# Raw k and v of the two last pairs copied out of PSUM, first norms ahead of the loop, roots a step earlier, zeros on TensorE

### Which function is being tuned?

```python
mod = (silu(c) @ wmod).reshape(2, 6, 1, 256)           # shifts, scales, gates
h = layernorm(x) * (1 + ca) + sa
# attention on h:
xn = layernorm(h) * g_norm
q = xn @ Wq; k, v = split(xn @ Wkv)                    # 16 heads of q, one of k and v
q = l2norm(16 * q) * 4; k = l2norm(k) * 4
out = softmax(q @ k.T) @ v @ Wout
x = x + ga * layernorm(out, g_out)
h = layernorm(x) * (1 + cb) + sb
x = x + gb * moe(h)                                    # 8 experts of width 176, top 2
```

### What was edited?

For pairs 2 and 3 ScalarE copies raw k and v from the bank of `kv` to `kvn` right after the squares, which frees the bank; VectorE then scales `kvn` in place, with a semaphore of its own (`late_scaled`). The squares go to a tile of their own. The jobs are listed anew: `xt2`, `kv2`, `sq2` and the first norm of pair 2 (`first2`) stand ahead of scores(0), `first3` ahead of the loop, `xt3` and `kv3` in step 0; `<p2` and `<p3` end in steps 1 and 3 where they ended in steps 2 and 4, and the two roots are begun one or two steps earlier; `qp10` and `qp11` move to steps 1 and 2, `qs10` and `qs11` on ScalarE to steps 5 and 6. TensorE starts before the rows of silu are ready and multiplies a tile of zeros, 128x512, ten times in its start list (`zero`), into the bank of `qp01`. GpSimd fills that tile.

```diff
@@ -48,8 +48,8 @@
 JOB_BANKS = (
-    "mods:O0 modh:O1 wm:S11 xt0:S10 qp00:X qp01:Y kv0:O0 xt1:O1 qt00:S00 kv1:X qt01:S01 kt0:S10 "
-    "kt1:O1 qp10:Y xt2:Y qp11:X kv2:Y kt2:Y xt3:X kv3:Y kt3:Y qt10:X qt11:X mod1:Y mod2:Y "
+    "mods:O0 modh:O1 wm:S11 xt0:S10 qp00:X qp01:Y kv0:O0 xt1:O1 kv1:X qt00:S00 xt2:S11 qt01:S01 kv2:Y kt0:S10 "
+    "xt3:O0 kt1:O1 kv3:Y qp10:X kt2:Y qp11:X kt3:Y qt10:X qt11:X mod1:Y mod2:Y "
     "qp20:X qp21:Y z0:Y qt20:X wo00:Y qt21:X wo01:Y wo02:Y wo03:Y "
     "qp30:X qp31:Y z1:Y qt30:X wo10:Y qt31:X wo11:Y wo12:Y wo13:Y "
     "z2:Y wo20:Y ht0:X wo21:Y lg0:X wo22:Y wo23:Y "
@@ -77,20 +77,20 @@
-ROOTS = ["a0", "a1", "q00", "q01", "p0", "a2", "p1", "p2", "p3", "c0", "d0", "c1", "d1"]
+ROOTS = ["a0", "a1", "a2", "q00", "q01", "p0", "p1", "p2", "p3", "c0", "d0", "c1", "d1"]
 POOL_ROOTS = ["q10", "q11", "q20", "q21", "q30", "q31"]
 WIDEST = KT - TILES
-PE_START = ["mods", "modh", "wm", "xt0", "qp00", "qp01", "kv0", "xt1", "qt00", "kv1", "qt01", "kt0"]
-ACT_START = ["mods", "wkg", "modh", "xt0", "qp00", "qp01", "qs00", "sq0", "xt1", "qt00", "qt01", "kt0", "sq1", "v0"]
-DVE_START = [">a0", "<a0", "first0a", "st1", ">a1", "first0b", "own", "wkc", "<a1", "first1", "st2", ">q00", "st3", "<q00", ">q01",
-             "var1", "<q01", ">p0", ">a2", "qs01", "qt00", "<p0", "ks0", "qt01", "kt0", ">p1", "vl0", "<a2", "<p1", "ks1", "kt1"]
-PE_AT = {0: ["kt1", "qp10"], 1: ["xt2", "qp11", "kv2"], 2: ["kt2"], 3: ["xt3", "kv3"], 4: ["kt3"], 5: ["qt10"], 6: ["qt11", "mod1"], 7: ["mod2"]}
-ACT_AT = {0: ["kt1", "v1", "qp10"], 1: ["xt2", "qp11"], 2: ["sq2"], 3: ["kt2", "v2", "xt3"], 4: ["sq3", "qs10"], 5: ["kt3", "v3", "qs11"],
-          6: ["qt10", "qt11"], 7: ["mod1", "mod2"], 27: ["ht0"], 29: ["ex0"]}
-DVE_BETWEEN = {2: [">p2"], 4: [">p3"]}
-DVE_AT = {0: ["vl1", "first2"], 1: ["var2"], 2: ["<p2", "ks2", "fn6", "kt2", "fn7", "vl2"], 3: ["var3"], 4: ["<p3", "ks3", "kt3", "vl3"],
+PE_START = ["zero", "zero", "zero", "mods", "modh", "zero", "zero", "zero", "wm", "zero", "zero", "zero", "xt0", "zero",
+            "qp00", "qp01", "kv0", "xt1", "kv1", "qt00", "xt2", "qt01", "kv2", "kt0"]
+ACT_START = ["mods", "wkg", "modh", "xt0", "qp00", "qp01", "sq0", "xt1", "qs00", "qt00", "xt2", "sq1", "qt01", "kt0", "sq2", "v0"]
+DVE_START = [">a0", "<a0", "first0a", "st1", ">a1", "first0b", "own", "wkc", "<a1", "first1", "st2", "st3", ">a2", ">q00", "var1", "<a2",
+             "<q00", ">q01", "first2", "<q01", ">p0", "qs01", "qt00", "<p0", "ks0", "qt01", "kt0", ">p1", "vl0", "first3", "<p1", "ks1"]
+PE_AT = {0: ["xt3", "kt1", "kv3"], 1: ["qp10"], 2: ["kt2", "qp11"], 4: ["kt3"], 5: ["qt10"], 6: ["qt11", "mod1"], 7: ["mod2"]}
+ACT_AT = {0: ["xt3", "kt1"], 1: ["v1", "sq3"], 2: ["qp10"], 3: ["kt2", "v2", "qp11"], 5: ["kt3", "v3", "qs10"],
+          6: ["qs11", "qt10", "qt11"], 7: ["mod1", "mod2"], 27: ["ht0"], 29: ["ex0"]}
+DVE_AT = {0: ["kt1", "var2", ">p2"], 1: ["<p2", "ks2", "vl1"], 2: ["var3", ">p3", "kt2", "vl2"], 3: ["<p3", "ks3"], 4: ["kt3", "vl3"],
           6: ["qt10", "qt11"], 14: ["rows1"], 15: ["rows2"],
           23: [">c0"], 24: ["<c0", "x0", ">d0"], 25: ["<d0", "m0"], 28: ["lg0"], 29: ["rw0"]}
@@ -331,6 +333,7 @@
             nc.gpsimd.memset(pool_c[:, :], -0.5).then_inc(constants, 1)
             nc.gpsimd.memset(ones[:, :], 1.0).then_inc(constants, 1)
             nc.gpsimd.memset(average[:, :], 1.0 / D).then_inc(constants, 1)
+            nc.gpsimd.memset(blank[:, :], 0.0).then_inc(blank_ready, 1)
             pool.wait_ge(constants, 3)
             links = [0]
@@ -362,12 +365,12 @@
                 pool.wait_ge(half(f"qp{g}{c}"), nth_half(f"qp{g}{c}"))
                 inverse_root(q_ss[:, c, :], eps_q[:, tile_of(g), :], f"q{g}{c}")
-            for name in ("a0", "a1", "q00", "q01", "p0", "a2", "p1", "p2"):
+            for name in ("a0", "a1", "a2", "q00", "q01", "p0", "p1", "p2"):
                 power(name)
             pool.wait_ge(variance_ready, 1)
             query_norm(1, 0)
+            power("p3")
             query_norm(1, 1)
-            power("p3")
             for g in range(2, GROUPS):
                 query_norm(g, 0)
                 query_norm(g, 1)
@@ -398,13 +401,17 @@
                 act_e.wait_ge(ready(job), nth(job))
                 src = place(job).rearrange("p (t h d) -> p t h d", t=2, h=2)
                 for i in range(2):
-
-                    ins = nc.scalar.activation(kvn[:, 2 * p + i, 0, :], src[:, i, 0, :], ACT.Square, accum_out=k_ss[:, p, i:i + 1])
+                    ins = nc.scalar.activation(k_squares[:, p, i, :], src[:, i, 0, :], ACT.Square, accum_out=k_ss[:, p, i:i + 1])
                 ins.then_inc(half(job), 1)
+                if p > 1:
+                    nc.scalar.copy(kvn[:, 2 * p:2 * p + 2, :, :].rearrange("p t h d -> p (t h d)"), place(job)).then_inc(free(job), 1)
             def value_high(p):
-                act_e.wait_ge(free(f"kv{p}"), nth(f"kv{p}"))
+                if p > 1:
+                    act_e.wait_ge(late_scaled, p - 1)
+                else:
+                    act_e.wait_ge(free(f"kv{p}"), nth(f"kv{p}"))
                 nc.scalar.copy(v[:, HI, 2 * p:2 * p + 2, :], kvn[:, 2 * p:2 * p + 2, 1, :]).then_inc(v_high, 1)
             def high_part(job, dst):
@@ -672,8 +679,12 @@
             def keys_and_values(p):
                 job = f"kv{p}"
-                nc.vector.tensor_tensor(kvn[:, 2 * p:2 * p + 2, :, :].rearrange("p t h d -> p (t h) d"), place(job).rearrange("p (r d) -> p r d", d=DH),
-                                        root_of(f"p{p}").unsqueeze(2).broadcast_to([P, 4, DH]), ALU.mult).then_inc(free(job), 1)
+                rows = kvn[:, 2 * p:2 * p + 2, :, :].rearrange("p t h d -> p (t h) d")
+                if p > 1:
+                    dve.wait_ge(free(job), nth(job))
+                src = rows if p > 1 else place(job).rearrange("p (r d) -> p r d", d=DH)
+                nc.vector.tensor_tensor(rows, src, root_of(f"p{p}").unsqueeze(2).broadcast_to([P, 4, DH]),
+                                        ALU.mult).then_inc(late_scaled if p > 1 else free(job), 1)
             def query_scale(g, c):
                 job = f"qp{g}{c}"
@@ -843,8 +854,6 @@
                     dve.wait_ge(pv_done, t - 1)
                 nc.vector.tensor_tensor(plo[:, t % 2, :], p32[:, t % 3, :], phi[:, t % 3, :], ALU.subtract).then_inc(plo_ready, 1)
-                for job in DVE_BETWEEN.get(t, []):
-                    other(job)
                 if j:
                     total = psums[:, g % 2, :]
                     if j == 1 and g >= 2:
@@ -868,6 +877,7 @@
             def mod_rows(job):
                 c, row, rows = {"mods": (0, 0, 1), "modh": (1, 1, 1), "mod1": (2, 2, 2), "mod2": (3, 4, 2)}[job]
+                pe.wait_ge(silu_ready, 1)
                 pe.wait_ge(dma_mod[c], 16)
                 take(job)
                 for k in range(KC):
@@ -914,7 +924,10 @@
                                            start=(c == 0), stop=(c == KC - 1))
                 if kind == "kt":
                     p = int(n)
-                    pe.wait_ge(free(f"kv{p}"), nth(f"kv{p}"))
+                    if p > 1:
+                        pe.wait_ge(late_scaled, p - 1)
+                    else:
+                        pe.wait_ge(free(f"kv{p}"), nth(f"kv{p}"))
                     take(job)
                     for i in range(2):
                         mm = pe.transpose(place(job)[:, i * P:(i + 1) * P], kvn[:, 2 * p + i, 0, :], ident)
@@ -1040,8 +1053,12 @@
                                        start=(j == 0 and s == 0), stop=(j == KT - 1 and s == 2))
                 mm.then_inc(pv_done, 1)
-            pe.wait_ge(silu_ready, 1)
+            pe.wait_ge(constants, 3)
+            pe.wait_ge(blank_ready, 1)
             for job in PE_START:
+                if job == "zero":
+                    pe.matmul(place("qp01"), average[:, :], blank[:, :], start=True, stop=True)
+                    continue
                 if job == "xt0":
                     pe.wait_ge(dma_small, 32)
                 job_on_bank(job)
```

More of the change, by code:

```diff
@@ L164, in block_program @@
         q_raw = sb("q_raw", [P, 2, BANK])
+        blank = sb("blank", [P, BANK])
         logits = sb("logits", [P, E])
@@ L202, in block_program @@
         kvn = sb("kvn", [P, KT, 2, DH], F32, early)
+        k_squares = sb("k_squares", [P, PAIRS, 2, DH], F32, early)
         wmod_sb = sb("wmod_sb", [P, 6, KC, D], F32, early)
@@ L242, in block_program @@
             "cond_exp silu_ready constants dve_chain root_in root_out root_done pool_chain pool_root").split())
-        (z_normed, variance_ready, gain_ready, centred, v_high, v_ready, q_scaled) = map(sem, (
-            "z_normed variance_ready gain_ready centred v_high v_ready q_scaled").split())
+        (z_normed, variance_ready, gain_ready, centred, v_high, v_ready, q_scaled, blank_ready, late_scaled) = map(sem, (
+            "z_normed variance_ready gain_ready centred v_high v_ready q_scaled blank_ready late_scaled").split())
```

### Where does the old version spend its time?

How to read it: one execution, slowest core, us unless ns; L and a number is a source line. 1 busy time by engine, 2 the same in 40 slices (tenths; PEclk the granted TensorE clock), 3 DMA queues, 4 the chain that set the end, 5 groups by cost and what they waited for, 6 DMA issues and landing times.

```text
span 220.5 us, 2428 instructions; the slowest of 8 cores (216.4 to 220.5 us)
## 1 busy us (share of the span) xinstructions
PE 192.7 (87%) x794; PEld 143.7 (65%) x794; DVE 145.6 (66%) x308; ACT 105.5 (48%) x216; POOL 31.4 (14%) x56
## 2 busy tenths in 40 slices
PE   0649979928849999999999999999999989999994
PEld 0424756716738666688885688887887757677773
DVE  1496776669465531877996695998979956764221
ACT  2222656851764547627555746466646340136140
POOL 0111520058120003600002700003000000000000
PEclk9996978985988999969999979999999999999999
DMA  4899820000000019940000000000000000000000
GB/s 97 290 320 262 264 93 0 3 0 0 0 0 0 0 35 269 305 180 0 4 0 0 3 0 0 3 0 0 0 3 0 0 0 1 0 0 3 24 0 24
DMA packets 4956, 12.03 MB, mean 55 GB/s; under 512 B 848, under 2 KB 2384, under 8 KB 4816
## 3 DMA queue, kind: packets, MB, share of 16 engines
q1 hardware_dynamic: 4944, 11.88, 17.7%
HBM read 11.61 MB, written 0.26 MB: 54 GB/s over the span
## 4 chain that ended last, share of the span: by engine, by line
PE 62%; DVE 14%; issue 9%; ACT 8%; DMA 3%; POOL 2%; SPq 0%; DVEq 0%; ACTq 0%; POOLq 0%
PE pS L1018 15%; PE pO L1039 13%; PE pS L988 9%; PE pO L999 4%; PE pY L953 4%; DVE plo L845 3%; PE pY L945 3%; PE pX L929 3%; ACT phi L472 3%; DMA wmod_sb<-in_wmod 3%; PE pY L929 3%; ACT p L476 3%; POOL root_y L347 2%; DVE psums L855 2%; DVE acc L722 2%
## 5 line engine op out<-in xcount | busy, mean ns | idle before, releaser
L1018 PE MATMUL pS<-qT,kT 128*128 128x512 f32 x192 | 59.3, 449 | 3.9 <-DVE kT L666 1.9
L845 DVE TENSOR_TENSOR plo<-p,phi 128x1024 fp32r<-128x1024 f32 x32 | 39.2, 1224 | 25.0 <-ACT p L476 24.7
L1018 PEld LDWEIGHTS pS<-qT,kT 128*128 128x128 f32 x192 | 38.1, 204 | 15.7 <-issue 3.0
L472 ACT ACTIVATE phi<-pS 128x1024 fp32r<-128x1024 f32 x32 | 33.3, 1039 | 16.0 <-PE pS L1018 15.9
L1039 PE MATMUL pO<-phi,v 128*128 128x512 f32 x128 | 37.1, 414 | 0.0
L476 ACT ACTIVATE p<-pS 128x1024 f32<-128x1024 f32 x32 | 33.2, 1038 | 0.0
L1039 PEld LDWEIGHTS pO<-phi,v 128*128 128x128 f32 x128 | 26.0, 204 | 6.0
L855 DVE TENSOR_TENSOR psums<-psums,p 128x1024 f32<-128x1024 f32 x24 | 29.2, 1218 | 0.0
L347 POOL TENSOR_TENSOR root_y<-root_v,pool_c 128x4 f32<-128x4 f32 (+2 forms) x13 | 13.4, 1034 | 108.4 <-DVE root_v L599 76.9
L1039 PE MATMUL pO<-plo,v 128*128 128x512 f32 x64 | 20.5, 403 | 1.1 <-DVE plo L845 1.1
L988 PE MATMUL pS<-w_sb,hT 128*128 128x352 f32 x64 | 20.1, 459 | 0.0
(11 more groups left out here) (166 smaller groups left out, 224.0 us busy)
## 6 DMA issues: line engine op xcount, KB each, us to landing
w_sb<-in_w SPq DMA_DIRECT2D x4, 704.0 KB, 10.2
wq_sb<-in_wq SPq DMA_DIRECT2D x4, 512.0 KB, 9.7
wout_sb<-in_wout SPq DMA_DIRECT2D x4, 512.0 KB, 15.5
w_sb<-in_w SPq DMA_DIRECT2D x1, 1408.0 KB, 15.1
wmod_sb<-in_wmod SPq DMA_DIRECT2D x2, 512.0 KB, 13.1
x_rest<-in_x SPq DMA_DIRECT2D x3, 256.0 KB, 9.7
wmod_sb<-in_wmod SPq DMA_DIRECT2D x2, 256.0 KB, 5.7
x_own<-in_x SPq DMA_DIRECT2D x1, 256.0 KB, 4.4
```

Source lines behind the costliest of these rows:

```text
L472: nc.scalar.activation(phi[:, t % 3, :].rearrange("p (c n) -> p c n", c=CH), src, ACT.Exp, scale=16.0).then_inc(phi_ready, 1)
L845: nc.vector.tensor_tensor(plo[:, t % 2, :], p32[:, t % 3, :], phi[:, t % 3, :], ALU.subtract).then_inc(plo_ready, 1)
L1018: mm = pe.matmul(pS[t % 2][:, c, :], kT[:, a, j * P:(j + 1) * P], qT[:, g % 2, m, c * BANK:(c + 1) * BANK], start=(s == 0), stop=(s == 2))
```

### How fast was the old version?

| | |
|---|---|
| median of 3 runs | 223.66 us (222.38 to 224.48) |
| profiled execution | 222.26 us, span 220.5 us on its slowest core (7) |
| spans of the cores | 216.4 to 220.5 us |
| mean granted TensorE clock of the cores | 0.946 to 0.976 |
| PE busy | 192.7 us, 87% of the span |
| DVE, ACT, POOL busy | 145.6, 105.5 and 31.4 us |
| chain that ended last | PE 62%, DVE 14%, issue 9%, ACT 8%, DMA 3%, POOL 2% |

### What was predicted before the run?

The first head group was taken as bound by TensorE, standing still mostly for late key pairs. Waits 7.6, slow scores 2.4, moved jobs 0.5 and zeros 0.5, less DVE's 0.5 or 1, gave about 10.5 us: 213.0 us, range 208.5 to 218.5.

### What happened to the run time?

Change in run time: -5.2%.

The changed kernel takes 212.03 us (median of 4; 211.0, 211.4, 212.7 and 230.0) against 223.2 us before. The ratio is 0.9479, 95% interval 0.9401 to 0.9557, some 11.6 us less.

A forecast was written before the change was run, and what follows sets the result against it.

The forecast's parts named there:

- the two waits: First head group: PE's waits for scaled kvn (5.7 us) and kT's low half (1.9 us) nearly all go, 7.6 us.
- The slow scores: Six score matmuls after each wait, 2.93 or 2.92 us against 1.74 between the waits, get faster: 2.4 us saved.
- VectorE was to give back: In the loop, DVE is nearly full once the gaps are gone and gives back 0.5 or 1 us.
- The moved jobs: Pair 2's transposes and kv (0.6, 2.0 us) leave the loop; with DVE's norm now before kt0, about 0.5 us gained.
- The zeros: Ahead of qp00, zeros warm PE: its four matmuls (3.24 us against 1.88) gain up to 1.4 us, counted as 0.5.
- The case for slower: Six slow-clock zeros around wm push xt0 back 3 us; waits move to qt10 and DVE: 226 us; chance 0.03 slower.

### Why was the prediction right, and which terms were off?

The main cause of the 11.6 us is that PE (TensorE) no longer stands still for k of the two last pairs. From scores(0) to the first scores of the second group, the loop's stretch here, a core took 43.95 us before and takes 31.24 us after, 12.7 us less, all medians of the 8 cores. Of these, 6.8 us are time in which PE stood still (counted with the clock held up, PE idle or on zeros for 9.2 us before and idle for 2.4 us after), 3.3 us the low clock behind two long waits, and 2.6 us work of pair 2 that now stands ahead of scores(0). In the piece ahead, from the transpose of the core's own rows to scores(0), the work and a new wait cost 3.1 us, and the zeros at the start bring 2.3 us. So a little under half of the gain is the clock, in two places, and the waits themselves are the larger single part.

- **Nearly all of the two waits were to go, 7.6 us.** Right in the mechanism, 1.2 us too large. The waits of 5.7 us for the scaled k went whole; of the 1.9 us for the low half of the transposed k, one wait of 1.2 us stayed, at pair 3. Two parts of the change were taken out one at a time. With the roots of pairs 2 and 3 ended where they were before, the kernel took 214.3 us against 211.4, as the transposes of pair 3 waited 1.65 us for their k again. Without the copies of raw k and v, PSUM banks stayed held, the query products waited 1.3 and 1.4 us, and the kernel took 214.4 us. These two cost 1.9 and 2.9 us of the loop's stretch. That the rest of the 12.7 us, beyond the clock's share, comes from the earlier start of the chains is argued from what is left over: no run took that part out by itself.
- **The slow scores behind them too, 2.4 us.** Right in kind, 0.9 us too small. With zeros multiplied in the two waits of the kernel before, and nothing else changed, k came no sooner and the stretch fell from 43.95 to 40.63 us: 3.3 us. The prediction took the six score matmuls behind each wait (2.93 us against 1.74) and left out the weighted values after them, 1.45 us against 1.07 for four on the core that it read, and 1.9 us on others.
- **VectorE was to give back 0.5 or 1 us in the loop.** About right: it is at 26.4 of 31.2 us, PE has a new wait of 0.7 us for the scaled k of pair 1, and the one for the transposed queries grew from 0.3 to 0.5 us.
- **The moved jobs were to bring 0.5 us.** This term had the wrong sign. Pair 2's work took 2.6 us out of the loop's stretch and, with what came with it, put 3.1 us ahead of scores(0): 0.5 us lost. The prediction counted VectorE's 1.8 us of norm and 2.6 us of PE work partly hidden in gaps; it did not see a new wait of 2.0 us. The product of pair 1 with Wkv came before the first query transposes on PE but had to take the PSUM bank of the first query product, which ScalarE scaled only after the squares of k of pair 0 and the copy of pair 1's xT. (On core 7 the root for that scaling, one place later on GpSimd than before, was itself ready only 0.04 us ahead of it; on core 0 it was ready 0.43 us ahead.) With the product of pair 1 put on another bank the wait was 0.8 us, the piece ahead of scores(0) fell from 16.34 to 15.18 us, and the kernel took 209.9 us.
- **The zeros were to bring 0.5 us.** Far too small. From the transpose of the own rows to the first product with Wkv a core took 7.5 us before and 5.2 us after, 2.3 us less. With the zeros left out of the changed kernel this was 8.0 us, and the kernel took 213.5 us, 2.1 us more. Without them the first query product took 3.75 us and not 1.95, and the second, which the prediction left out, 2.6 us and not 1.88. The prediction read 3.24 us for the first on one core, where most had 3.75 before too, and what it took back ahead of that product did not come: it began 1.65 us behind the transpose of the own rows, and 2.1 us before the change.
- **The case for slower** (six zeros at the low clock, 0.8 us each, push the own rows back by 3 us) did not come, though it took one product for half of what it is: three products took 2.74 us at the full clock. They ran in time in which PE had nothing else to do, as it still waited 0.5 us for the own rows on core 7, and the transpose of the own rows began at 15.3 us where it had begun at 14.9.

The predicted 213.0 us lies 1 us from the measured 212.0 us in part by luck. PE's standing still, with VectorE's part taken off, was put at 7.1 us and was 6.8; the moved jobs were taken 1.0 us too well, the slow scores and the zeros 0.9 and 1.8 us too low, and the total hides it.

### What carries over to other kernels?

Cut the timeline at two or three marks that every core has and compare the pieces, not the totals: a piece of 31.24 us that repeats to 0.03 us on eight cores shows effects that the total's interval of 1.6% can't. When the producer of a late operand is a long chain over four engines, start the chain earlier and give its PSUM bank back by a copy; then check, for each job that moved up, who last holds the bank it takes, since one such bank cost 1.2 to 2.6 us here. Work that is moved ahead of a stretch is not gone: look for it in the piece before. Zeros on TensorE are a probe as well as a remedy: put into a wait, they part the wait's cost from that of the clock behind it, but first read how long one takes.

### What did the runs show of the hardware?

- **Zeros raise the clock.** The first six instructions on the tile of zeros took 5.11 us, the next six 2.74 us: 0.85 against 0.46 us each, the low and the full level of the two (1.2 and 2.4 GHz), with only the zeros and the two small products of the conditioning rows up to there. With the zeros left out PE was still at the low level at 17 us, and four products of 128x512 took 3.75 us. The Trainium skill, in "TensorE: Matmul & The Clock Gate", section "Part 1: The HAM clock gate", says that throttled is the default and that activity releases it. By that rule the trace agrees, and shows that products of zeros are activity.
- **A wait of 2 us was followed by the low clock on some cores and not on others.** After the change PE waited 1.9 to 2.0 us for a bank, at the full clock from 9.4 us up to there on core 7. Six cores stayed at it (eight products of 128x256 in 1.97 us) and two fell to the low level (2.59 and 2.65 us on cores 5 and 7); from the own rows to scores(0) these took 17.8 us instead of 16.2 to 16.4. With the roots of pairs 2 and 3 ended late again, waits of 1.65 and 0.92 us were followed by the low level on three cores, and on five they were not. The same section of the Trainium skill says of the rise of the clock that its point differs from run to run; here it is the fall that differs, between cores of one execution, and no run shows whether the reason is the same.
- **It fell behind narrow products too.** After the first group PE makes 16 products of one column each in 1.92 us, with no wait that the profile shows behind them. The six score products that follow took 2.89 us on core 7 and 1.64 us on core 0 of the changed kernel.
- **A 128x512 float32 product is two instructions on PE**, as the 18 instructions for 9 products show. 4, 8 and 18 of them took 1.88, 3.59 and 7.88 us at the full clock, so each further one adds 0.43 us.
- **A root on POOL took 1.0 us, or nearly 2.0 us** while VectorE ran its 1024-wide operations (1.98 us in the loop after the change). The two coincide in the traces; no run tried it by itself.
